# Audio tower: the sum of distance and density on GpSimd, the copies of v on ScalarE

### What is the reference?

```python
q = split_heads(x @ Wq.T)
k = split_heads(x @ Wk.T)
v = split_heads(x @ Wv.T)
diff_sq = jnp.maximum(q_norm_sq + k_norm_sq - 2.0 * qk, 0.0)
denom = jnp.maximum((1.0 - CURV * q_norm_sq) * (1.0 - CURV * k_norm_sq), 1e-06)
cosh_arg = jnp.maximum(1.0 + 2.0 * CURV * diff_sq / denom, 1.0)
distance = jnp.where(cosh_arg > 1.0, jnp.arccosh(jnp.maximum(cosh_arg, 1.0 + 1e-12)), 0.0)
attn = jax.nn.softmax(-distance, axis=-1)
out = jnp.einsum('bhnm,bhmd->bhnd', attn, v)
```

### What was edited?

VectorE no longer writes dsum. GpSimd writes it for both halves, behind the four stores and ahead of both sums of the roots. The copies of v out of PSUM go from VectorE to ScalarE, each behind the split of q and k of the same half.

```diff
--- before.py
+++ after.py
@@ -507,11 +507,6 @@
                     dve.tensor_scalar(den[:, u, half * 512:(half + 1) * 512], PB[half][:, :], 1e-6, None,
                                       ALU.max).then_inc(S["den_ready"], 1)
 
-            def add_density(a, u):
-                dve.wait_ge(S["dist_ready"], 4 * a + 2 * u + 2)
-                dve.wait_ge(S["den_ready"], 4 * a + 2 * u + 2)
-                dve.tensor_tensor(dsum[:, u, :], dist[:, u, :], den[:, u, :], ALU.add).then_inc(S["dsum_ready"], 1)
-
             def probabilities(a, u):
 
                 dve.wait_ge(S["e_ready"], 2 * a + u + 1)
@@ -605,8 +600,6 @@
                     dve.tensor_tensor(x2[:, :, :], M2[:, :].rearrange("p (u n) -> p u n", u=2), held[:, :, :],
                                       ALU.add).then_inc(S["x2_ready"], 1)
                     stats(lambda u: x2[:, u, :], st3, mv3, b, "st3_ready", "mv3_ready", S["x2_ready"], i)
-                if att:
-                    add_density(a, 0)
                 if back:
                     inverse(sd3, rs3, b, "sd3_ready", "rs3_ready")
 
@@ -617,16 +610,9 @@
                                           ALU.subtract, ALU.mult).then_inc(S["xn_ready"], 1)
                 if att:
                     densities(a, 1)
-                    add_density(a, 1)
-                if front:
-                    for u in range(2):
-
-                        dve.wait_ge(S["v_done"], 2 * f + u + 1)
-                        for c in range(2):
-                            own = slice(64 * c, 64 * c + 64)
-                            dve.tensor_copy(v[1 - par][own, u, :, c, :, 0:HD],
-                                            PS[own, 2 * u + 1, 0:DM].rearrange("p (j g e) -> p j g e", j=8, g=2))\
-                               .then_inc(S["v_ready"], 1)
+                if front:
+                    for u in range(2):
+
                         dve.wait_ge(S["sq_ready"], 2 * f + u + 1)
                         if u == 0:
                             wait(dve, S["xy_done"], f)
@@ -787,6 +773,14 @@
                                    PS[own, 2 * u, :].rearrange("p (a h e) -> p a h e", a=2, h=HEADS), ACT.Copy)\
                        .then_inc(S["data_ready"], 1)
 
+            def values(f, par, u):
+                act.wait_ge(S["v_done"], 2 * f + u + 1)
+                for c in range(2):
+                    own = slice(64 * c, 64 * c + 64)
+                    act.activation(v[1 - par][own, u, :, c, :, 0:HD],
+                                   PS[own, 2 * u + 1, 0:DM].rearrange("p (j g e) -> p j g e", j=8, g=2), ACT.Copy)\
+                       .then_inc(S["v_ready"], 1)
+
             def weights(a, u):
 
 
@@ -838,6 +832,7 @@
                     roots(a, 0)
                 if front:
                     split(f, 0)
+                    values(f, par, 0)
                 if back:
                     act.wait_ge(S["xnt_done"], i)
                     wait(act, S["lg_done"], b)
@@ -849,6 +844,7 @@
                 act.preload_act_table_set("natural_log_exp_and_others")
                 if front:
                     split(f, 1)
+                    values(f, par, 1)
                 if att:
                     weights(a, 0)
                 if front:
@@ -922,6 +918,11 @@
                             pool.indirect_dma_start(rows[:, :], bass.IndirectOffsetOnAxis(ap=ix[:, u, :], axis=0),
                                                     xrow[par][:, u, :], None).then_inc(S[done], 16)
                 if att:
+                    for u in range(2):
+                        pool.wait_ge(S["dist_ready"], 4 * a + 2 * u + 2)
+                        pool.wait_ge(S["den_ready"], 4 * a + 2 * u + 2)
+                        pool.tensor_tensor(dsum[:, u, :], dist[:, u, :], den[:, u, :], ALU.add)\
+                            .then_inc(S["dsum_ready"], 1)
                     for u in range(2):
                         pool.wait_ge(S["ra_ready"], 2 * a + u + 1)
                         pool.wait_ge(S["rb_ready"], 2 * a + u + 1)
```

### Where does the old version spend its time?

How to read it: one execution, slowest core, us unless ns; L and a number is a source line. 1 busy time by engine, 2 the same in 40 slices (tenths; PEclk the granted TensorE clock), 3 DMA queues, 4 the chain that set the end, 5 groups by cost and what they waited for, 6 DMA issues and landing times.

```text
span 1358.7 us, 23282 instructions
## 1 busy us (share of the span) xinstructions
PE 1218.1 (90%) x6712; PEld 1019.5 (75%) x6712; DVE 870.3 (64%) x2078; ACT 709.0 (52%) x1250; POOL 364.6 (27%) x513
## 2 busy tenths in 40 slices
PE   5999999999999999854999999999999999999995
PEld 4677777777777777643888888888888888888884
DVE  6799977888787877644655545655555555565541
ACT  3666666666666555433544544544444444455441
POOL 0124433433333434331012222222111222222222
PEclk9899977889788888756999999999999999999998
DMA  2001101111111110036444444434334444443311
GB/s 82 9 24 43 54 24 40 39 39 39 39 39 39 39 39 33 32 136 214 122 114 112 117 114 124 107 102 110 111 101 123 112 112 112 124 113 96 89 28 20
DMA packets 81704, 107.60 MB, mean 79 GB/s; under 512 B 8704, under 2 KB 55424, under 8 KB 81664
## 3 DMA queue, kind: packets, MB, share of 16 engines
q1 hardware_dynamic: 67648, 88.49, 21.0%
q0 software_dynamic: 14016, 18.62, 7.5%
HBM read 76.29 MB, written 26.59 MB: 76 GB/s over the span
## 4 chain that ended last, share of the span: by engine, by line
PE 25%; DMA 11%; POOL 7%; issue 5%; DVE 2%; ACT 2%; SPq 1%; POOLq 0%; DVEq 0%; ACTq 0%
PE PB L1062 16%; PE PB L1078 7%; POOL result L1241 6%; DMA result<-oy,tok 6%; DMA xg<-rows 5%; PE PB L1048 2%; DVE oy L1189 1%; DVE hid L1198 1%; ACT hh L1099 1%; ACT act L1139 1%; SPq L126 1%; POOL tok L1228 0%; POOL gsel L1229 0%; POOLq L1244 0%; DVEq L86 0%
## 5 line engine op out<-in xcount | busy, mean ns | idle before, releaser
L1241 POOL DMA_INDIRECT result<-oy,tok x76 | 133.7, 1759 | 508.9 <-DVE oy L1189 466.3
L1062 PE MATMUL PB<-xh,wah 128*128 128x512 f32 x608 | 244.3, 402 | 2.1 <-DVE xl L1102 2.1
L1062 PE MATMUL PB<-xl,wah 128*128 128x512 f32 x608 | 241.5, 397 | 0.0
L1062 PE MATMUL PB<-xh,wal 128*128 128x512 f32 x608 | 239.3, 394 | 0.0
L1198 DVE TENSOR_TENSOR hid<-PB,act 128x512 f32<-128x512 f32 x152 | 105.2, 692 | 209.3 <-ACT act L1139 169.8
L1099 ACT ACTIVATE hh<-hid 128x512 fp32r<-128x512 f32 x152 | 96.0, 631 | 227.3 <-DVE hid L1198 227.3
L1102 DVE TENSOR_TENSOR hl<-hid,hh 128x512 fp32r<-128x512 f32 x152 | 105.3, 693 | 111.3 <-ACT hh L1099 111.3
L1078 PE MATMUL PB<-wbl,hh 128*128 128x256 f32 x608 | 172.0, 283 | 0.0
L1078 PE MATMUL PB<-wbh,hl 128*128 128x256 f32 x608 | 172.0, 283 | 0.0
L1078 PE MATMUL PB<-wbh,hh 128*128 128x256 f32 x608 | 171.3, 282 | 0.0
L1139 ACT ACTIVATE act<-PB 128x512 f32<-128x512 f32 x152 | 90.8, 597 | 139.0 <-PE PB L1062 139.0
(11 more groups left out here) (166 smaller groups left out, 2167.0 us busy)
## 6 DMA issues: line engine op xcount, KB each, us to landing
wa<-in_w SPq DMA_DIRECT2D x152, 256.0 KB, 2.8
wb<-in_w SPq DMA_DIRECT2D x152, 128.0 KB, 2.8
xg<-rows SPq DMA_DIRECT2D x19, 528.0 KB, 3.8
pt<-in_patches SPq DMA_DIRECT2D x16, 256.0 KB, 3.2
held<-h SPq DMA_DIRECT2D x16, 256.0 KB, 2.6
result<-x SPq DMA_DIRECT2D x16, 256.0 KB, 2.3
rows<-pad SPq DMA_DIRECT2D x5, 528.0 KB, 3.7
result<-oy,tok POOLq DMA_INDIRECT x76, 4.3
```

The lines of the kernel that those rows point to most:

```text
L1062: mm = pe.matmul(PS[:, bank + c % 2, :], a[:, c, w, m, :], b[:, m, :], start=(m == 0 and t == 0), stop=(m == KC - 1 and t == 2))
L1241: pool.indirect_dma_start(out[:, :], bass.IndirectOffsetOnAxis(ap=tok[:, t, :], axis=0), oy[:, t, :], None, compute_op=ALU.add).then_inc(S ...
```

### How long did it take before?

| what | us |
| --- | --- |
| median of 3 runs | 1370.24 (1362.43 to 1375.29) |
| span of the profiled execution | 1358.7 |
| attention, 34 to 540 us: busy PE, VectorE, ScalarE, GpSimd | 480.20, 417.22, 320.01, 181.88 of 506.00 |
| granted clock of TensorE, 34 to 540 us | 0.88 of full speed |
| start of the last prob (u = 1) of three steps in a row | 299.54, 332.50, 367.96 |
| two copies of v on VectorE, for one u | 0.87 |

### What was expected?

A step was taken as a loop through several engines, with a nearly gapless ScalarE run. +1.9 us where ScalarE is last, +0.5 where TensorE is, half each of 15 to 16 steps: +15 to +20 us, 1387 us (1370 to 1402).

### What happened to the run time?

The kernel now needs 1.3% more time.

| | before | after |
| --- | --- | --- |
| median of 19 runs, us | 1370.24 | 1383.69 |
| lowest and highest run, us | 1357.12, 1382.75 | 1376.57, 1391.83 |
| span of the profiled execution, us | 1358.7 | 1386.2 |

The ratio of after to before is 1.0126, with a 95% interval of 1.0095 to 1.0157: slower by about 1%. The medians are 13.5 us apart, a ratio of 1.0098.

A forecast was written before the change was run, and what follows sets the result against it.

The forecast's parts named there:

- the delay of the first root: ScalarE's first root waits for the first dsum on GpSimd, which ends near 316.7 instead of 314.9 us: 1.9 us later.
- The copies on ScalarE: ScalarE gets two pairs of copies of v, about 0.7 us each, so 1.4 us more a step.
- The second sum: The second dsum, on GpSimd, ends near 319.3 us, ahead of ScalarE's second root, which then no longer waits.
- The wait it counted on: ScalarE's wait for the second dsum, ahead of its second root: 1.43 us a step, forecast to be given back.
- Steps that end with TensorE: Where TensorE's low clock sets the step's end, only the later copy of v for u = 1 counts, about +0.5 us.
- The rival: Earlier transposes keep TensorE's clock high; 35.5 us steps shrink towards 33, time about 1358 us; chance of over 1% faster: 0.09.

### Why was the prediction right?

The prediction was 1387 us with a range of 1370 to 1402, from a loss of 15 to 20 us; the median is 1383.69 us, a loss of 13.5 us by the medians and of 17 us by the ratio of 1.0126. It named the delay of the first root rightly and nearly at its size. That the total came out so near was in part luck: of a mean step's growth of 1.31 us, 1.58 is that delay, and two parts that its sum had at about nothing nearly cancelled, +0.59 us from the first root to the last exp and -0.86 us from there to the next prob.

**The main cause is the first sum of distance and density on GpSimd.** It begins only when GpSimd has issued its four stores (in one step of the profile after these ended at 376.12 us and the sum began at 376.14) and takes 2.36 instead of 1.19 us, so ScalarE's first root comes later. The prediction put this at 1.9 us (its own two times, 316.7 against 314.9, give 1.8). Measured from the last prob of the step before, the first root moved from 15.3 to 17.0 us in steps where TensorE embeds at the high clock, and from about 17.4 to 19.1 us in the others: 1.7 us in both. In five other kernels, in 24 of their 27 steps at the high clock, it stood at 16.8 to 17.2 us when the first sum was on GpSimd and at 15.2 to 15.9 us when it was on VectorE.

That this sum also sets the time is shown by one pair of kernels, which differ only in its engine (in both, GpSimd's sums of the roots also wait for VectorE's small products): they took 0.9996 (VectorE) and 1.0295 (GpSimd) of the time before, by the medians 1.0006 and 1.0266. That difference includes one more thing that goes with the sum: while it runs, it holds VectorE's scaling of xrow, from 0.74 to 2.04 us, and the second density behind it. How much of the 3.0% is the late root and how much that hold was not separated, and the two traces show only 0.86 us of it a step. Without the added wait, the whole change with this sum back on VectorE took 1.0250, longer than the whole change itself, since another wait grew (below). So for the change as it stands, the cause is read from its trace and borne out with the wait added; it was not shown by undoing it alone.

**The copies on ScalarE cancel against the wait they replace.** The prediction had 1.4 us of copies against a wait of 1.43 us. They measured 0.79 us a pair, 1.58 us a step, and the wait ahead of the second root went from 1.43 us to none. From first root to last exp, a step of the loop took 16.69 us before and 16.78 us after. Moved alone, the copies gave 0.9976 of the time before, with an interval of 0.9912 to 1.0041, but 1.0078 by the medians: that run doesn't settle what they cost. Two others say more: with the copies on ScalarE, the first sum on VectorE and the added wait, the kernel took the time of before (0.9996), and with both sums on GpSimd and the added wait it took 1.0295 with the copies on ScalarE and 1.0288 with them on VectorE.

**The second sum came later than forecast, and it did not matter.** The prediction had it end 2.6 us behind the first. In the step read after the change it ended 4.2 us behind, since GpSimd waited 1.83 us for VectorE's second density; with a pair of copies ahead of it, ScalarE reached its second root 0.75 us later still.

**The wait it counted on was not in every step.** The 1.43 us came from a race: GpSimd's sum of the roots began 0.12 us ahead of VectorE's second dsum and held it to 3.32 us. In three of 14 steps VectorE came first (by 0.05 us in one), took 1.23 us, and those steps had 15.15 us from first root to last exp. There the copies had nothing to fill, and TensorE's first transposes, which waited 1.88 us in the other steps of the loop, did not wait. That is part of why the average from first root to last exp grew by 0.59 us instead of 0.09.

**Steps that end with TensorE.** The prediction gave them +0.5 us and the others +1.9 us, half of each kind. Of 15 steps, 9 before and 8 after were over 34.3 us; the long ones grew from 36.75 to 37.96 us on average, the short ones from 31.85 to 33.65. So the long ones lost more than forecast and the short ones about what was forecast. One step after the change, of 41.51 us, weighs much in this: in it GpSimd's two sums of the roots ran back to back (4.81 us), two small products were held, and TensorE waited 3.33 us. Without it the long ones grew by 0.7 us. Nor did the prediction have the late first root in the steps with the low clock, where it came 1.7 us later too; there the wait of prob for TensorE at the end shrank from about 3.4 to 1.8 us and took nearly all of it up.

**The rival came half true.** It was that TensorE, served earlier, would hold the high clock through the end of the step. Its wait ahead of the first transposes did shrink, from 1.88 us in the steps of the loop to about 1.05 us, and the time from the last exp to the next prob from 2.22 to 1.36 us. That returned 0.86 us of each step, too little to outweigh the first sum. The clock itself hardly changed: over the 14 steps the granted clock was 0.88 before and 0.90 after, and the embedding was slow in 7 and 6 of them.

**What the prediction missed is that the parts don't add.** The sums moved alone cost 2.6%, twice the loss of both parts together. Alone, they let ScalarE reach its second roots sooner; GpSimd's two sums of the roots then ran back to back (4.65 us), held two products of VectorE of 0.2 us for 2.3 to 2.4 us each, and TensorE waited 3.6 us for them. The whole change with its first sum back on VectorE showed the same hold-up (4.81 us back to back, a wait of 3.54 us, and 1.0250), and with the added wait it was gone, with the loss (0.9996). In the whole change, ScalarE's second roots come later, and GpSimd paused for 0.57 us between its sums, in which the other products slipped through. But that is not all of it: with GpSimd made to wait for the products, the sums alone still took 1.0288, and the whole change 1.0295 instead of 1.0126. In that last kernel TensorE's two waits of 1.06 and 0.77 us had become one of 1.99 us, and the embedding ran at the low clock in all of 14 steps, against 6 of 14. So an edit that moved no work, only waits, went with a loss of 1.7%, more than that of the whole change. Which of its waits the clock answers to was not tried by itself and stays open, as does what the added wait would do to the kernel before.

### What carries over to other kernels?

Before moving an operation to an idle engine, read on the timeline where that engine stands in its own order when the operand is ready, and who waits for the result: here the idle engine was busy with four stores at just that moment, and the operation lay on the chain. An engine that is relieved gains nothing if it only waits longer at the end of the step. And when the parts of a change share a wait, measure them together and apart: here one part alone cost twice what both did.

### What did the runs show of the hardware?

A GpSimd sum over 128x1024 in f32 (2.36 us) can hold VectorE operations, small ones too, until it is done: a product of 128x32 went from 0.2 to 2.32 us, a scaling of 128x16 from 0.17 to 0.95 us, a scaling of two times 128x256 from 0.74 to 2.04 us. The Trainium skill, in "SBUF — State Buffer", section "Who interferes with whom", lists tensor_scalar among the operations that can contend, when its operands meet the conditions of a 2-port mode, and tensor_reduce among those that never do; the trace agrees with both: the two scalings above are such operations and were held, while the reduction of 128x512 to 128x32 took 0.69 us at 381.06 us after the change, in the middle of a GpSimd sum, and 0.69 us at 321.33 us before it, with none.

Steps with nearly the same work had very different lengths: from 30.46 to 37.67 us before, and up to a steady 40.9 us in the whole change with its first sum back on VectorE. In the long steps of both kernels a wait of TensorE came ahead of its transposes, of 1.88 us before and 3.54 us in the other, and its matmuls were slower behind it (3.76 us for the embedding instead of 1.97); in the steps of 30.46 us there was no such wait. Not every wait was followed by that: before, the embedding took 1.97 us in three of the loop's steps with a wait of 1.9 us.
